# Turning the rows of a routed layer by crossbar DMA instead of on TensorE

**Profiler page.** How to read it: one execution, slowest core, us unless ns; L and a number is a source line. 1 busy time by engine, 2 the same in 40 slices (tenths; PEclk the granted TensorE clock), 3 DMA queues, 4 the chain that set the end, 5 groups by cost and what they waited for, 6 DMA issues and landing times.

```text
span 1773.8 us, 38719 instructions
## 1 busy us (share of the span) xinstructions
PE 1707.4 (96%) x10980; PEld 972.9 (55%) x10980; DVE 1411.8 (80%) x5609; ACT 1123.7 (63%) x3324; POOL 1287.3 (73%) x3288
## 2 busy tenths in 40 slices
PE   2789999999999999999999999999999999899998
PEld 1455555555555555555555555555555555444444
DVE  6567778788888888888888888888888888666665
ACT  4566666677776777766777767766777666433332
POOL 4465558898888888888888888888888888312111
PEclk9999999999999999999999999999999999899999
DMA  6223323333333333333333333333333332011111
GB/s 171 59 60 78 89 48 76 69 80 79 79 78 77 76 78 81 77 77 79 78 76 77 79 79 77 80 75 78 75 81 78 76 78 66 13 54 60 60 60 42
DMA packets 267712, 131.00 MB, mean 74 GB/s; under 512 B 231954, under 2 KB 232109, under 8 KB 267500
## 3 DMA queue, kind: packets, MB, share of 16 engines
q1 hardware_dynamic: 263752, 121.72, 30.2%
q10 hardware_dynamic: 3748, 6.82, 1.0%
HBM read 67.12 MB, written 6.55 MB: 42 GB/s over the span
## 4 chain that ended last, share of the span: by engine, by line
PE 85%; DVE 5%; POOL 4%; issue 4%; ACT 1%; DMA 1%; SPq 0%; ACTq 0%; POOLq 0%; DVEq 0%
PE bank L204 23%; PE bank L205 23%; PE bank L206 23%; PE bank L784 5%; PE bank L786 5%; PE bank L811 3%; PE bank L800 1%; PE bank L728 1%; DVE scratch L1385 1%; PE bank L196 1%; POOL scratch L573 1%; DVE hb L218 1%; PE bank L924 1%; DMA scratch<-in_ctx_dram 0%; PE bank L741 0%
## 5 line engine op out<-in xcount | busy, mean ns | idle before, releaser
L204 PE MATMUL bank<-wh,scratch 128*128 128x512 f16 (+1 forms) x1936 | 736.7, 381 | 15.2 <-DMA scratch<-scratch 11.8
L205 PE MATMUL bank<-wl,scratch 128*128 128x512 f16 (+1 forms) x1936 | 736.3, 380 | 0.0
L206 PE MATMUL bank<-wh,scratch 128*128 128x512 f16 (+1 forms) x1936 | 736.1, 380 | 0.0
L1081 ACT ACTIVATE scratch<-bank,rc 128x128 f16<-128x128 f32 (+1 forms) x1536 | 417.2, 381 | 51.8 <-DVE rc L1377 51.8
L1385 DVE SCALAR_TENSOR_TENSOR scratch<-bank,rc,scratch 128x128 f16<-128x128 f32 (+1 forms) x1536 | 412.4, 341 | 44.1 <-ACT scratch L1081 44.0
L573 POOL TENSOR_TENSOR scratch<-scratch,cf 128x512 f16<-128x512 f16 (+1 forms) x384 | 394.4, 1048 | 16.3 <-ACT scratch L1081 13.4
L218 DVE BATCH_NORM_STATS2 hb<-bank 128x6 f32<-128x128 f32 (+1 forms) x1736 | 363.3, 276 | 35.9 <-PE bank L206 34.8
L206 PEld LDWEIGHTS bank<-wh,scratch 128*128 128x128 f16 (+1 forms) x1936 | 195.1, 101 | 225.2 <-issue 3.3
L204 PEld LDWEIGHTS bank<-wh,scratch 128*128 128x128 f16 (+1 forms) x1936 | 195.7, 101 | 196.7 <-DMA scratch<-scratch 15.9
L205 PEld LDWEIGHTS bank<-wl,scratch 128*128 128x128 f16 (+1 forms) x1936 | 195.1, 101 | 178.7 <-issue 3.5
L544 POOL TENSOR_TENSOR scratch<-xh,scratch 128x512 f16<-128x512 f32 x192 | 221.8, 1155 | 0.0
(11 more groups left out here) (253 smaller groups left out, 2364.1 us busy)
## 6 DMA issues: line engine op xcount, KB each, us to landing
scratch<-in_ctx_dram SPq DMA_DIRECT2D x160, 256.0 KB, 2.9
scratch<-in_x_dram SPq DMA_DIRECT2D x50, 256.0 KB, 2.6
scratch<-scratch SPq DMA_TRANSPOSE x434, 2.5
out_dram<-scratch ACTq DMA_DIRECT2D x25, 256.0 KB, 2.0
scratch<-in_ctx_dram SPq DMA_DIRECT2D x32, 164.0 KB
qu<-in_L_xattn_w_in_dram SPq DMA_DIRECT2D x4, 512.0 KB, 7.4
qu<-in_L_xattn_w_out_dram SPq DMA_DIRECT2D x1, 2048.0 KB, 11.1
qu<-in_L_ffn_W_dram SPq DMA_DIRECT2D x1, 768.0 KB
```

Of the source, the lines that this page charges most:

```text
L204: nc.tensor.matmul(bank[0:n, :], hi, w_hi, start=start, stop=False, skip_group_check=True)
L205: nc.tensor.matmul(bank[0:n, :], hi, w_lo, start=False, stop=False, skip_group_check=True)
L206: return nc.tensor.matmul(bank[0:n, :], lo, w_hi, start=False, stop=stop, skip_group_check=True)
L1081: last = nc.scalar.activation(kh[0:n, k, h, 2:RC], bank[0:n, n_h * D:n_h * D + D], ACT.Copy, scale=rc[0:n, k, h:h + 1])
```

**Old kernel.**

| what | value |
|---|---|
| time, median of 3 | 1776.61 us |
| the profiled execution: its time / its span | 1775.47 us / 1773.8 us |
| TensorE busy over the span | 1707.4 us (96%) |
| VectorE, ScalarE, GpSimd busy | 1411.8, 1123.7, 1287.3 us |
| 1640 to 1680 us (last stage): TensorE, VectorE, ScalarE busy | 40.00, 25.56, 13.01 us |
| same stretch: granted clock of TensorE, share of DMA time | 1.00, 0.18 |

**Computes.**

```python
x = x + xattn(layernorm(x), ctx, ctx, ...)      # mixed scores @ f_v, then @ w_out.T + b_out
y = layernorm(x)
x = x + y @ ffn_W[idx] + ffn_b[idx]             # idx = argmax(log_softmax(logits) + gumbel(u))
```

**Modification.** For tiles 0 to 23 ScalarE casts `xh` to a high half `yh` right behind the normalisation, and VectorE subtracts to get the rest `yl` behind the moments. SyncE's queue turns both by crossbar DMA into `yTh` and `yTl`. The transposes on TensorE stay for the last tile alone. The routed layer takes its eight products with the high half first and waits for the low half only ahead of the last four. Cut to the core, the diff is:

```diff
+                def routed_turn(i):
+                    wait(sp, b_f, i)
+                    sp.wait_ge(b_hi, i + 1)
+                    sp.dma_start_transpose(out=yTh, in_=yh).then_inc(b_thh, 16)
+                    sp.wait_ge(b_lo, i + 1)
+                    sp.dma_start_transpose(out=yTl, in_=yl).then_inc(b_thl, 16)
...
                 def out_step(i, k, groups):
                     wait(sp, b_resb, i - 1)
                     sp.dma_start(res[:, k, :], xf[rows(i), :]).then_inc(b_ld[k], 16)
+                    if has(i - 1):
+                        routed_turn(i - 1)
...
                 def out_routed(i, k):
-                    pe.wait_ge(b_lo, i + 1)
                     wait(pe, b_x2, i - 1)
+                    if i < QT - 1:
+                        pe.wait_ge(b_thh, 16 * i + 16)
+                    else:
+                        pe.wait_ge(b_hi, QT)
                     for c in range(CH):
-                        last = split_product(FF[k], P, yTh[:, c, :], yTl[:, c, :], fh[:, c, :], fl[:, c, :], c == 0, c == CH - 1)
+                        nc.tensor.matmul(FF[k][:, :], yTh[:, c, :], fh[:, c, :], start=(c == 0), stop=False, skip_group_check=True)
+                        nc.tensor.matmul(FF[k][:, :], yTh[:, c, :], fl[:, c, :], start=False, stop=False, skip_group_check=True)
+                    if i < QT - 1:
+                        pe.wait_ge(b_thl, 16 * i + 16)
+                    else:
+                        pe.wait_ge(b_lo, QT)
+                    for c in range(CH):
+                        last = nc.tensor.matmul(FF[k][:, :], yTl[:, c, :], fh[:, c, :], start=False, stop=(c == CH - 1), skip_group_check=True)
                     last.then_inc(b_f, 1)
...
-                        if h == HH and has(i - 1):
-                            out_turn(i - 1, 1 - k)
...
                 def out_high(i, k):
-                    act.wait_ge(b_xT, i + 1)
-                    wait(act, b_f, i)
+                    act.wait_ge(b_xhat, i + 1)
+                    wait(act, b_thh, 16 * i)
+                    nc.scalar.activation(yh, xh[:, k, :], ACT.Copy).then_inc(b_hi, 1)
...
-                    if has(i - 1):
-                        out_high(i - 1, 1 - k)
                     if has(i - 2):
                         out_store(i - 2, k)
                     out_deviation(i, k)
                     out_normalise(i, k)
+                    if i < QT - 1:
+                        out_high(i, k)
                 over_out_tiles(out_step)
-                out_high(QT - 1, (QT - 1) % 2)
+                out_high_turned(QT - 1)
...
+                def out_low(i, k):
+                    dve.wait_ge(b_hi, i + 1)
+                    wait(dve, b_thl, 16 * i)
+                    nc.vector.tensor_tensor(yl, xh[:, k, :], yh, ALU.subtract).then_inc(b_lo, 1)
...
-                    if has(i - 1):
-                        out_rest(i - 1, 1 - k)
                     if has(i - 2):
                         out_finish(i - 2, k)
                     out_residual(i, k)
                     out_moments(i, k)
+                    if i < QT - 1:
+                        out_low(i, k)
                 over_out_tiles(out_step)
-                out_rest(QT - 1, (QT - 1) % 2)
+                out_low_turned(QT - 1)
```

More of the change, by code:

```diff
@@ L402, in build @@
         yTl = cv.f16(DIM).rearrange("p (c n) -> p c n", c=CH)
+        yh, yl = cv.f16(DIM), cv.f16(DIM)
+        assert cv.at <= at_qs
         cv.at = at_free
@@ L414, in build @@
             sem("b_" + n) for n in "uh ul o resb x1 bn mv std rinv aff xhat xT hi lo f x2".split())
+        b_thh, b_thl = sem("b_thh"), sem("b_thl")
         OO, B_XT, FF, ZT = banks[4:6], banks[6], (banks[3], banks[7]), banks[2]
@@ L817, in out_turn @@
                     pe.wait_ge(b_xhat, i + 1)
-                    wait(pe, b_lo, i)
                     transpose_rows(B_XT, xh[:, k, :], P).then_inc(b_xT, 1)
                 def out_routed(i, k):
-                    pe.wait_ge(b_lo, i + 1)
                     wait(pe, b_x2, i - 1)
+                    if i < QT - 1:
+                        pe.wait_ge(b_thh, 16 * i + 16)
+                    else:
+                        pe.wait_ge(b_hi, QT)
                     for c in range(CH):
-                        last = split_product(FF[k], P, yTh[:, c, :], yTl[:, c, :], fh[:, c, :], fl[:, c, :], c == 0, c == CH - 1)
+                        nc.tensor.matmul(FF[k][:, :], yTh[:, c, :], fh[:, c, :], start=(c == 0), stop=False, skip_group_check=True)
[6 more added lines that the diff above has]
+                        last = nc.tensor.matmul(FF[k][:, :], yTl[:, c, :], fh[:, c, :], start=False, stop=(c == CH - 1), skip_group_check=True)
                     last.then_inc(b_f, 1)
@@ L1110, in out_normalise @@
                     act.wait_ge(b_aff, i + 1)
-                    wait(act, b_xT, i - 1)
+                    wait(act, b_lo, i - 1)
                     nc.scalar.activation(xh[:, k, 0:DIM - 1], x1[:, k, 0:DIM - 1], ACT.Identity, bias=aff[:, k, 1:2],
@@ L1115, in out_high, with out_high_turned @@
                 def out_high(i, k):
-                    act.wait_ge(b_xT, i + 1)
-                    wait(act, b_f, i)
+                    act.wait_ge(b_xhat, i + 1)
+                    wait(act, b_thh, 16 * i)
+                    nc.scalar.activation(yh, xh[:, k, :], ACT.Copy).then_inc(b_hi, 1)
+                def out_high_turned(i):
+                    act.wait_ge(b_xT, 1)
+                    act.wait_ge(b_f, i)
                     nc.scalar.activation(yTh, chunks(B_XT, P), ACT.Copy).then_inc(b_hi, 1)
@@ L1436, in out_moments, with out_low_turned @@
                     nc.vector.tensor_scalar(aff[:, k, 1:2], mv[:, k, 0:1], aff[:, k, 0:1], -1.0, ALU.mult, ALU.mult).then_inc(b_aff, 1)
-                def out_rest(i, k):
+                def out_low(i, k):
+                    dve.wait_ge(b_hi, i + 1)
+                    wait(dve, b_thl, 16 * i)
+                    nc.vector.tensor_tensor(yl, xh[:, k, :], yh, ALU.subtract).then_inc(b_lo, 1)
+                def out_low_turned(i):
                     dve.wait_ge(b_hi, i + 1)
```

**Effect.** New time over old: 0.9935, so faster.

The changed kernel takes 1764.50 us (median of 6 runs, 1762.02 to 1767.07), the kernel before 1776.74 us in its 6 runs (1770.93 to 1777.93). The ratio is 0.9935, with a 95% interval of 0.9925 to 0.9945: 9.8 to 13.3 us less. The profiled execution took 1762.02 us, with a span of 1760.3 us, and was the fastest of its six.

The account below looks back on a forecast made before the run. TensorE, with no idle time, was taken to bound the last stage. Savings of 10.6 us from the transposes in 24 tiles and 0.7 us in the last tile, 11.3 together, gave 1765.3 us, range 1762.0 to 1768.5.

Parts of the forecast that it names:

- The main cause: Last stage, TensorE: four fp32 transposes, 0.44 us a tile together, leave the first 24 of 25 tiles, saving 10.6 us.
- The last tile: End of the last stage: eight high-half products no longer wait for VectorE's 0.70 us subtraction, saving another 0.7 us.
- The transfers: Last stage: high half lands by about 1688.3, wanted at 1690.21, nearly 2 us of slack; low half lands near 1689.5.
- The feared slower way: Transfers queue behind each tile's 256 KB load and store; high half comes 2.5 us late, about 1826 us; chance of slower 0.04.
- The step that missed: ScalarE and VectorE chain of each tile: added cast and moved subtraction cancel; VectorE's wait before the residual shrinks 0.61 to about 0.15 us.

**Why the prediction was right.**

The prediction was 1765.3 us, from 1762.0 to 1768.5; measured were 1764.50 us, 9.8 to 13.3 us less than before. Its sum had two terms, and both were there. In the traces the last stage, from the VectorE instructions just ahead of it that form the low half of the output weights to the end, took 234.34 us before and 223.58 after: 10.76 us less, where the sum had 11.3.

- The main cause: in the steady tiles, those between the first and the last, TensorE never waits, before or after, and each loses four fp32 transposes of 0.44 us together; for 24 tiles the forecast was 10.6 us. The period of a tile fell from 8.96 to 8.53 us. With the transposes alone put back into the changed kernel, with nobody reading their output, it was 8.97 again, the last stage took 10.05 us more than in the changed kernel, and the time was 1774.53 us, a ratio of 0.9991 to before instead of 0.9935.
- The last tile: its eight products with the high half no longer wait for VectorE's 0.70 us subtraction, forecast at 0.7. The end from the last attention product on is 0.70 us shorter. The new order alone, in the kernel before, left the period at 8.97 us, shortened the last stage by 0.75 us, and took 1774.25 us against 1775.66.
- What the sum left out: in tile 0 no routed products of an earlier tile run while its rows are turned, so TensorE waits for the first transfer, and the first routed product comes 0.60 us later than before. That uses up the 0.62 us that tile 0's transposes had cost, so 23 tiles gain and not 24. With the transposes put back this wait was gone.
- The transfers: the high half was to land nearly 2 us ahead of its use. In the steady tiles it landed 2.5 us after its issue, some 1.7 us early, and the low half about 2.2 us early. The forecast took the start of VectorE's residual for the end of the products, which lies 0.2 us ahead of it. That this is a margin and no surplus was seen with two more transfers put ahead of each high half: the time rose to 1794.79 us.
- The feared slower way, transfers that land after some 7 us behind each tile's load and store, did not come: they are issued ahead of both, and took 2.4 to 2.6 us in 21 tiles. With the two added transfers ahead of it the high half met the store in the steady tiles and took 3.7 us.
- The step that missed: VectorE's wait ahead of the residual was to shrink from 0.61 to about 0.15 us, as the added cast and the dropped subtraction cancel. It grew to 1.30 us on average, as the VectorE instruction that forms the rest of u (its low half) took 1.29 us instead of 2.16. GpSimd's addition of the bias to the loaded rows no longer ran beside it, because its load now stands behind the transfers in SyncE's queue. This cost and gained nothing: with the loads one tile earlier the rest of u took 2.01 us, the wait was 0.57, the last stage 223.63 us against 223.58, and the time 1765.93 us, a ratio of 0.9946 (0.9929 to 0.9963) that can't be told from 0.9935.

That the median came within 0.8 us of the forecast is in part luck. The medians differ by 12.2 us, the stage by 10.76, which is within the interval of 9.8 to 13.3. In the two profiled executions 2.74 us more of the difference lie ahead of the last stage, where the granted clock of a short stretch was 0.67 before and 0.83 after and the change alters nothing; how much of the medians' difference is of this kind is not shown.

**What to carry to other kernels.**

Where one engine has no gap for a whole stage, work that is lifted off it is worth its time there, even if it takes longer elsewhere, as long as the result lands before it is wanted: here 0.44 us of TensorE a tile went to two transfers of 2.5 us, and it came off in 23 of 24 tiles; in the first, where TensorE had to wait for the transfer, nothing was gained. The Trainium skill, "VectorE: DVE Perf Modes", section "Rules for kernel authors", has TensorE for a 128 x 128 transpose if PSUM will do as its destination; by length these rows agree (0.11 us of TensorE for one, against 2.5 us until a transfer of four such blocks has landed), but here it was the engine that bounds the stage that decided. The margin has to be read for each transfer, from issue and landing to the first use, and with what else is then in flight: some 1.7 us stood here, and the 1.2 us by which the transfer was longer beside a store would have taken most of it.

**What the runs showed of the hardware.**

The same VectorE instruction, the rest of u over 128 x 1024, takes 1.28 us alone and 2.30 us where GpSimd's 1.27 us addition starts 0.04 us ahead of it; in one tile of the kernel before VectorE starts 0.05 us ahead, and there it takes 1.28 us and the addition 2.35. With the loads one tile earlier it took 2.08 us beside an addition of 1.71. The new subtraction on VectorE took 0.69 us alone and 0.92 us beside a 0.41 us GpSimd instruction. So the one that starts later waits, and the two do not share. This is in line with the Trainium skill, "SBUF — State Buffer", section "Who interferes with whom", by which a VectorE instruction with two SBUF inputs contends with a GpSimd instruction that reads SBUF, for a pair of ports that is locked to one of them; where GpSimd started first the pair took 2.34 us from start to end, some 0.2 us less than the two one after the other. It was not looked for: a load that was pushed back by the new transfers moved the addition out of the way.
